# Attention's output bias: a GpSimd add to the kept rows in place of a TensorE product

### Which function is being tuned?

```python
xn = _layernorm(x, axis=-1)                      # x: 6250 x 256, float32
# attention, on xn
q, k, v = xn @ wq.T, xn @ wk.T, xn @ wv.T        # split into 4 heads of 64
k, v = _layer_norm(k, ...), _layer_norm(v, ...)
kv = einsum('bhsd,bhse->bhde', k, v) / S
ga = einsum('bhsd,bhde->bhse', q, kv)
mix = ga @ wo.T + bo                             # bo: 256 values
x = x + gnn(xn, edges) + mix
```

### Which lines change?

The bias row is loaded into all 128 partitions. After its last power of the first pass, and once all rows have been normalised from `xk`, GpSimd adds the bias to each of the 49 tiles of `xk` in place. TensorE's product with the row of ones is dropped, and VectorE's add of a tile waits for GpSimd's add of that tile as well as for TensorE.

```diff
-        bo_row, ones_row = sb("bo_row", [1, D], F32), sb("ones_row", [1, P], F32)
+        bo_rows = sb("bo_rows", [P, D], F32)
...
-                sp.dma_start(bo_row[:], w["bo"].rearrange("(o d) -> o d", o=1)).then_inc(b_in, 16)
+                sp.dma_start(bo_rows[:], w["bo"].partition_broadcast(P)).then_inc(b_in, 16)
...
-                nc.gpsimd.memset(ones_row[:], 1.0).then_inc(zero_kv, 1)
...
                 for t in range(TILES):
                     pool.wait_ge(head_var, t + 1)
                     power(nc, mem, hs[:, t % 4, :], 2 * HEADS).then_inc(head_rstd, 1)
+                pool.wait_ge(b_in, 16 * B_LOADS)
+                pool.wait_ge(rows_ready, TILES)
+                for t in range(TILES):
+                    nc.gpsimd.tensor_tensor(xk[:, t, :], xk[:, t, :], bo_rows[:], ALU.add).then_inc(bo_added, 1)
...
                     to = bank[5 + u % 2][:, 0:D]
-                    nc.tensor.matmul(to, ones_row[:], bo_row[:], start=True, stop=False)
                     for a in range(HALVES):
-                        last = nc.tensor.matmul(to, xT[:, u % 2, a * P:(a + 1) * P], m_sb[:, a, :], start=False, stop=(a == HALVES - 1))
+                        last = nc.tensor.matmul(to, xT[:, u % 2, a * P:(a + 1) * P], m_sb[:, a, :], start=(a == 0), stop=(a == HALVES - 1))
...
                         dve.wait_ge(mixed, u + 1)
+                        dve.wait_ge(bo_added, u + 1)
                         nc.vector.tensor_tensor(xk[:, u, :], bank[5 + u % 2][:, 0:D], xk[:, u, :], ALU.add).then_inc(mix_read, 1)
```

More of the change, by code:

```diff
@@ L271, in sort_stage @@
         v_part, kvb = sb("v_part", [P, HALVES], F32), sb("kv_blocks", [P, HALVES, P], F32)
+        bo_added = sem("bo_added")
         w_in, b_in, mix_own, wT, wTd = sem("mixw_in"), sem("mixb_in"), sem("mix_own"), sem("mixw_T"), sem("mixw_Td")
@@ L444, in attention @@
                         pe.wait_ge(wTd, 4)
-                        pe.wait_ge(zero_kv, 3)
+                        pe.wait_ge(zero_kv, 2)
                     if t is not None:
```

### Where does the old version spend its time?

How to read it: one execution, slowest core, us unless ns; L and a number is a source line. 1 busy time by engine, 2 the same in 40 slices (tenths; PEclk the granted TensorE clock), 3 DMA queues, 4 the chain that set the end, 5 groups by cost and what they waited for, 6 DMA issues and landing times. The chain is left out here.

```text
span 4179.7 us, 67497 instructions
## 1 busy us (share of the span) xinstructions
PE 3413.7 (82%) x14978; PEld 2530.4 (61%) x14980; DVE 2482.8 (59%) x6458; ACT 1073.2 (26%) x2364; POOL 485.9 (12%) x512
## 2 busy tenths in 40 slices
PE   1878627776666679999989999999999995999950
PEld 0555414444333268888878888878888884666640
DVE  7997779999987687777761111123333333455547
ACT  0431103478999900000000000000000000222223
POOL 1530010000000000000000000000111112442225
PEclk6987559999999889999999999999999997999985
DMA  3000001245555467777767777768777777333334
GB/s 92 1 1 31 32 20 76 108 182 225 238 244 241 191 236 240 241 241 240 246 205 254 245 245 245 245 205 272 265 256 262 258 263 244 108 95 97 96 97 140
DMA packets 225859, 754.75 MB, mean 181 GB/s; under 512 B 27616, under 2 KB 104055, under 8 KB 224207
## 3 DMA queue, kind: packets, MB, share of 16 engines
q1 hardware_dynamic: 177492, 558.61, 41.2%
q10 hardware_dynamic: 36396, 163.77, 9.6%
q0 software_dynamic: 11856, 31.03, 2.0%
HBM read 552.44 MB, written 200.85 MB: 180 GB/s over the span
## 5 line engine op out<-in xcount | busy, mean ns | idle before, releaser
L1134 PE MATMUL psum<-counts_slot,h_hi 128*128 128x512 f32 x3456 | 1113.7, 403 | 33.2 <-DMA counts_slot<-counts 33.2
L1134 PE MATMUL psum<-counts_slot,h_lo 128*128 128x512 f32 x3456 | 1071.6, 391 | 0.0
L943 PE MATMUL psum<-hot_col,hot_lane 128*128 128x512 bf16 x2208 | 585.6, 403 | 249.0 <-DVE hot_col L918 166.7
L1134 PEld LDWEIGHTS psum<-counts_slot,h_lo 128*128 128x128 f32 x3456 | 651.3, 188 | 139.9
L1134 PEld LDWEIGHTS psum<-counts_slot,h_hi 128*128 128x128 f32 x3456 | 638.0, 189 | 156.2 <-issue 35.1
L943 PEld LDWEIGHTS psum<-hot_col,hot_lane 128*128 128x128 bf16 x2208 | 308.2, 145 | 526.7 <-issue 456.1
L918 DVE TENSOR_SCALAR hot_col<-iota_h,step_cols 128x512 bf16<-128x512 f16 x2208 | 606.0, 357 | 0.0
L1455 DVE TENSOR_TENSOR z<-psum,bn_rows 128x256 f32<-128x256 f32 x147 | 62.4, 425 | 820.7 <-PE psum L1163 819.2
L1440 DVE TENSOR_TENSOR bn_rows<-bn_rows,counts_slot 128x512 f32<-128x512 f32 (+1 forms) x612 | 404.1, 660 | 50.6 <-DVE bn_rows L1440 36.4
L968 ACT COPY bucket_tiles<-psum 128x512 f32<-128x512 f32 (+1 forms) x637 | 360.7, 566 | 193.9 <-POOLq L954 173.6
L971 ACT COPY psum<-zeros 128x512 f32<-128x512 f32 x636 | 382.7, 602 | 0.1
(11 more groups left out here) (324 smaller groups left out, 3676.1 us busy)
## 6 DMA issues: line engine op xcount, KB each, us to landing
counts_slot<-counts SPq DMA_DIRECT2D x576, 768.0 KB, 4.1
counts<-bucket_tiles ACTq DMA_DIRECT2D x180, 768.0 KB, 3.3
w<-in_L_ffn_w SPq DMA_DIRECT2D x32, 512.0 KB, 9.7
slot_x<-slot_rows SPq DMA_DIRECT2D x113, 129.0 KB, 2.2
row_plus_b<-in_L_ffn_b SPq DMA_DIRECT2D x113, 128.0 KB, 3.0
counts<-bucket_tiles ACTq DMA_DIRECT2D x12, 1024.0 KB, 3.9
token_rows<-token_out SPq DMA_DIRECT2D x48, 256.0 KB, 2.7
counts_slot_last<-counts SPq DMA_DIRECT2D x36, 256.0 KB, 2.7
```

The lines of the kernel that those rows point to most:

```text
L943: nc.tensor.matmul(mem.psum[:, bass.ds(bank, CHUNK)], hot_lane[:, j, :, i], hot_col[:, j, i, :], start=False, stop=False, skip_group_check ...
L1134: last = nc.tensor.matmul(sums_of[parity(n)][a][:, :], form(rows[:, s, a * P:(a + 1) * P]), form(cells), start=start, stop=stop)
```

### How long did it take before?

| | before |
|---|---|
| time, median of 3 runs | 4182.46 us |
| time of the profiled execution | 4181.54 us |
| its span | 4179.7 us |
| TensorE busy in the span | 3413.7 us (82%) |
| VectorE busy | 2482.8 us (59%) |
| ScalarE busy | 1073.2 us (26%) |
| GpSimd busy | 485.9 us (12%) |
| from 120 to 288 us (first pass): VectorE busy, granted clock | 155.4 of 168 us, 1.00 |
| from 288 to 316 us (between the passes): VectorE busy, granted clock | 24.35 of 28 us, 0.57 |
| from 316 to 343 us (second pass begins): VectorE busy, granted clock | 18.19 of 27 us, 0.58 |
| from 372 to 400 us: VectorE busy, granted clock | 22.11 of 28 us, 0.83 |

### What did the forecast say?

The prediction took VectorE's compare-exchanges in the sort of the edges to bound the kernel, since every later stage waits for the sort. Its sum was 4182 - 24 + 21 = 4179 us, range 4158 to 4191.

### What happened to the run time?

About level: a run takes 0.29% less time than it did.

| | before | after |
|---|---|---|
| time, median of 10 runs | 4183.85 us (4177.61 to 4188.34) | 4171.43 us (4168.88 to 4173.91) |
| time of the profiled execution | 4181.54 us | 4169.94 us |
| its span | 4179.7 us | 4168.1 us |
| VectorE busy in the span | 2482.8 us (59%) | 2499.5 us (60%) |
| GpSimd busy in the span | 485.9 us (12%) | 529.3 us (13%) |

The ratio is 0.9971, with a 95% interval of 0.9961 to 0.9981: the kernel became 12.4 us, or 0.29%, faster. That small number is the difference of two larger ones, and both can be read from the traces. VectorE adds the first tile of the second pass at 321.6 us before and at 339.8 us after, 18.2 us later; it adds the last at 479.5 us before and at 467.5 us after, 12.0 us earlier. So the stretch ahead of the second pass lost 18.2 us, and the pass itself gained 30.2 us.

What follows compares the result with a forecast made beforehand.

Steps and rivals of the forecast that it cites:

- "within 0.2%": Whole kernel: the time stays within 0.2% of the kernel before; chance 0.40.
- The gain, forecast as 24 us: Attention's second pass: without the bias product most of VectorE's 30.3 us of waits for TensorE go; 24 us gained.
- the deduction for the clock: Second pass: TensorE, less busy, may get the low clock for longer, so the sort's transposes take twice as long; some 6 us.
- The loss, forecast as 21 us: Beside VectorE's exchanges: 49 GpSimd adds cost VectorE about 25 us, perhaps 4 of them in its idle time; 21 lost.
- The hint: Last stage: a one-column VectorE instruction beside a GpSimd add took 0.67 us, another 0.15; read as about 0.5 us kept out.
- 4 us off for its idle time: Of the 25 us that the GpSimd adds cost VectorE, perhaps 4 fall into its idle time.
- The adds gate nothing by themselves: GpSimd's 49 adds, from about 288 us at some 0.72 us each, run well ahead of the VectorE adds that need them.
- The slow way that the prediction named: Each GpSimd add keeps VectorE out for its full 0.72 us, 35 us in all against 24 gained; kernel at 4193 us.

### Why the prediction held its range and missed the sizes of both terms

**The main cause of the outcome.** The change takes a TensorE product off the path and puts a hold-up of VectorE on it, and the first is the larger. With the product dropped alone (the bias left out) the kernel took 4151.3 us against 4181.7, 30.4 us less; with the GpSimd adds alone (the product left in) it took 4205.1 us, 23.4 us more. Together they brought 12.4 us, from 4183.85 to 4171.43 us. The sum of the two halves is 7.0 us; the difference of 5 lies inside the intervals of the two runs, each some 14 us wide. At the end of the sort the traces, of one execution each, give 36.1 us gained, 20.2 us lost and 12.1 us for both, so there the halves come to 4 us more than both brought, and not less. The second pass was 4.8 us longer with both halves than with the product dropped alone, of which 4.3 are VectorE's waits (10.9 us against 8.0 for transposed keys, 2.7 against 1.3 for TensorE's product); what lengthened them was not tried.

**The outcome as a whole.** The time forecast was 4179 us, the range of 4158 to 4191 holds the 4171.4 measured, and the account of a gain on TensorE's side that the GpSimd adds pay back in part was right. But it was to be nearly all of the gain, 21 of 24 us, and it was 18 of 30; "within 0.2%" had the largest chance (0.40), and the kernel became faster by 0.29% (0.19 to 0.39%), which had 0.36. Both terms of the sum were off in the same direction, by 6 and by 3 us, and the range, 33 us wide, held their sum.

**The gain, forecast as 24 us, was 30.** The mechanism held: VectorE's sort sets the pace, it stood idle 30.3 us for TensorE's product ahead of its add, and these waits fell to 2.7 us. The step that failed is the deduction for the clock. The prediction said that TensorE, with less to do, may be granted the low clock for longer, and took some 6 us off. The opposite was measured: in the second pass the granted clock, a mean over stretches at its two levels of 1.2 and 2.4 GHz, was 0.69 before (TensorE busy 147.2 of 158.3 us) and 0.85 after (85.0 of 128.1 us), and 0.87 with the product dropped alone. Nothing was given back: VectorE's waits for transposed keys, which a lower clock was to lengthen, were 11.9 us before and 10.9 after. The pass went from 157.9 to 127.7 us between its first and its last add.

**The loss, forecast as 21 us, was 18 ahead of the second pass.** Here too the mechanism held. The hint was one VectorE instruction of the last stage that ended together with a GpSimd add and took 0.67 us, read as a GpSimd add keeping VectorE from its operands for about 0.5 us. In the change an exchange with both inputs in SBUF takes 1.21 us beside the adds and 0.68 us without them, 0.53 us more. The term was mis-sized in its count: the prediction let all 49 adds hold VectorE up for 0.5 us, 25 us, and took 4 us off for its idle time. In the trace 56 VectorE instructions ran beside the adds, and 40 of them, all with their inputs in SBUF, took 0.29 to 0.55 us longer than in the kernel before: 19.1 us in all, 0.48 us each. The other 16 kept their time, and 12 of these have an input in PSUM. VectorE's busy time from the start of the adds to the pass rose to match, from 29.89 to 49.12 us, and its idle time there gave back 1.0 us (3.6 to 2.6) and not 4. The two misses within this term, too many hold-ups and too much idle time to hide them in, in part cancelled. With the adds alone, the first VectorE add was 18.4 us late, and the whole kernel lost 23.4 us.

**Why reading matters.** That it is the reading and not GpSimd's being busy is what a run with 49 GpSimd memsets of the same 128x256 in place of the adds shows: six exchanges within SBUF ran beside the memsets and kept their 0.68 us (512 columns) and 0.48 us (320). The Trainium skill, page "SBUF — State Buffer", section "Who interferes with whom", states that a VectorE instruction with two SBUF inputs contends with a GpSimd instruction that reads SBUF, and not with one that only writes it, since the second input comes through a read interface that both share. The traces here agree on both counts: for an exchange of 512 columns 1.21 us beside adds and 0.68 us beside memsets, and 0.48 us, unchanged, for an exchange of 320 columns with an input in PSUM while adds were running.

**What held as forecast.** The adds gate nothing by themselves. They were slower than the 0.72 us of the last stage, as they alternated with VectorE's instructions: 0.97 us in the median and 43.0 us in all. But the last one ended near 331 us, ahead of the first VectorE add at 339.8 us. The slow way that the prediction named, 0.72 us of hold-up for each of the 49 adds, did not occur: 0.48 us in the mean was measured, for 40 VectorE instructions.

### What carries over to other kernels?

Moving an elementwise operation to an idle GpSimd isn't free where VectorE is the engine that sets the pace: count VectorE's instructions that take their inputs from SBUF alone and run beside it, and charge each meeting what a trace shows for it (0.48 us in the mean here, beside adds of 128x256). Spread over the 49 adds, the 18.2 us come to 0.37 us each, where VectorE's own add of a tile, with one input in PSUM, takes 0.42 us. By this estimate, handing the add to the idle engine cost the busy one nearly as much as an add of its own. Look for meetings that cost nothing, such as stretches in which VectorE waits or reads PSUM. A gain and a loss in neighbouring stretches are best read by one marker instruction at the border of the two, here the first and the last add of the pass: the total of 12 us alone hides 30 gained and 18 lost.

### What did the runs show that was not expected?

- A single VectorE copy within SBUF that writes 256 columns took 5.06 us in place of 0.29 beside back-to-back GpSimd memsets. It did not alternate with them, as the exchanges did with the adds, but ended with the last of them. The same copy beside the adds took 0.29 us. The page "SBUF — State Buffer" of the Trainium skill, section "Who interferes with whom", states that VectorE in a 2-port mode, which a copy can enter, contends with GpSimd, and that whichever comes second is blocked fully until the other's instruction ends. The 5.06 us agree with a block, though over 20 memsets and not one. Beside the adds the copy shows none; the add that started 0.02 us behind it took 0.85 us in place of 0.72, so that it may have been the one to wait. Whether this copy runs in that mode, and what decides who waits, was not tried.
- TensorE's granted clock in the second pass rose, from 0.69 to 0.85, when the 98 products for the bias were taken away from the 294 with `m_sb` and the bias, and its busy share fell from 93% to 66%. With the GpSimd adds alone, and so with all its work, it stayed at 0.69 (from 340 to 500 us). Why the higher level was granted for more of the time was not tried.
- A VectorE operation of two columns with one SBUF input (`v_part<-v_gain_shift`) took 0.69 us beside the adds and 0.16 us without, and one of 256 columns (`kv_blocks<-kv_blocks`) 0.71 us and 0.29, so two SBUF inputs aren't the only form that is held up.
